# Perceiver block on one core: the opening loads of Wq, Wk and the first context cut smaller and reordered, with the opening transposes and splits

### Which function is being tuned?

```python
def _L0_xattn_ref(q, kv, Wq, Wk, Wv, Wo, bo):     # q = _layernorm(x), kv = ctx_512
    qh = (q @ Wq).reshape(B, N, NUM_HEADS, HEAD_DIM).transpose(0, 2, 1, 3)   # 16 heads of 64
    kh = (kv @ Wk).reshape(B, M, NUM_HEADS, HEAD_DIM).transpose(0, 2, 1, 3)
    vh = (kv @ Wv).reshape(B, M, NUM_HEADS, HEAD_DIM).transpose(0, 2, 1, 3)
    scores = jnp.einsum('bhnd,bhmd->bhnm', qh, kh) * scale
    attn = jax.nn.softmax(scores, axis=-1)
    out = jnp.einsum('bhnm,bhmd->bhnd', attn, vh)
    out = out.transpose(0, 2, 1, 3).reshape(B, N, INNER)
    return out @ Wo + bo
...
x = x + _L0_xattn_ref(_layernorm(x, axis=-1), ctx_512, ...)
x = x + _L0_attn_ref(_layernorm(x, axis=-1), L0_attn_k, L0_attn_v)
x = x + _L0_ffn_ref(_layernorm(x, axis=-1), ...)
```

### What does the change do?

The load of Wq is cut into a quarter, a quarter and a half, and that of Wk into two halves; the new order is x, quarter of Wq, first context, half of Wk, second quarter of Wq, other half of Wk, small loads, rest of Wq. TensorE runs 13 dummy transposes instead of 20, then turns the context and half of Wk ahead of the tokens. The tokens are turned, split and used in two halves, in a PSUM bank each; so are the first two query chunks. `query_keys(0)` takes the even heads of both chunks first. On ScalarE and VectorE the splits of Wq's third and fourth quarter come later (the fourth quarter's lo part inside the score loop, at g = 1), and the context's split comes earlier.

```diff
...
@@ -335,14 +337,19 @@
                 load_w2(e)
             sp.dma_start(x_sb[:, :, :], x.rearrange("(j b) s d -> (b s) j d", j=NJ)).then_inc(x_in, 16)
             wq_v = wq.rearrange("(c p) n -> p c n", p=P)
-            sp.dma_start(wq_sb[:, :, 0:BANK], wq_v[:, :, 0:BANK]).then_inc(wq_in[0], 16)
-            sp.dma_start(wk_sb[:, :], wk).then_inc(wk_in, 16)
             ctx_v = ctx_in.rearrange("b (p c) d -> b p c d", c=KC)
+            sp.dma_start(wq_sb[:, :, 0:256], wq_v[:, :, 0:256]).then_inc(wq_in[0], 16)
             sp.dma_start(ctx_in32[:, 0], ctx_v[0]).then_inc(ctx_ld[0], 16)
+            def key_weights(half):
+                cols = slice(BANK * half, BANK * (half + 1))
+                sp.dma_start(wk_sb[:, cols], wk[:, cols]).then_inc(wk_in[half], 16)
+            key_weights(0)
+            sp.dma_start(wq_sb[:, :, 256:BANK], wq_v[:, :, 256:BANK]).then_inc(wq_in[1], 16)
+            key_weights(1)
             sp.dma_start(rw_sb[:, :], router_w).then_inc(rw_in, 16)
             sp.dma_start(b1_sb[0:E * HC, :], b1.rearrange("e (m p) -> (e m) p", p=P)).then_inc(b1_in, 16)
             sp.dma_start(b1_sb[E * HC:E * HC + 2 * E, :], b2.rearrange("e (m p) -> (e m) p", p=P)).then_inc(b1_in, 16)
-            sp.dma_start(wq_sb[:, :, BANK:INNER], wq_v[:, :, BANK:INNER]).then_inc(wq_in[1], 16)
+            sp.dma_start(wq_sb[:, :, BANK:INNER], wq_v[:, :, BANK:INNER]).then_inc(wq_in[2], 16)
             sp.dma_start(bo_bc[:, :], bo.rearrange("(a d) -> a d", a=1).to_broadcast([P, D])).then_inc(bo_in, 16)
             sp.dma_start(ctx_in32[:, 1], ctx_v[1]).then_inc(ctx_ld[1], 16)
             sp.dma_start(v_sb.rearrange("p (i d) -> p i d", i=NB), bank_v.rearrange("(p i) d -> p i d", i=NB)).then_inc(v_in, 16)
@@ -552,41 +559,44 @@
                 for _ in range(n):
                     pe.transpose(dst[:, 0:P], ident[:, :], ident[:, :])
             pe.wait_ge(consts, 1)
-            keep_clock(20, bank(1, 1))
+            keep_clock(13, bank(1, 1))
+            turn_ctx(0)
+            def turn_wk(half):
+                pe.wait_ge(wk_in[half], 16)
+                for m in range(4 * half, 4 * half + 4):
+                    mm = pe.transpose(bank(1, 2 + half)[:, (m % 4) * P:(m % 4 + 1) * P], wk_sb[:, m * P:(m + 1) * P], ident[:, :])
+                mm.then_inc(wkT_ps, 1)
+            turn_wk(0)
             pe.wait_ge(normed, NJ)
             for c in range(DC):
                 for j in range(NJ):
-                    mm = pe.transpose(bank(0, 2)[:, (c * NJ + j) * P:(c * NJ + j + 1) * P], xn[:, j, c * P:(c + 1) * P],
-                                      ident[:, :])
-            mm.then_inc(xT_ps, 1)
+                    mm = pe.transpose(bank(0, 2 + c)[:, j * P:(j + 1) * P], xn[:, j, c * P:(c + 1) * P], ident[:, :])
+                mm.then_inc(xT_ps, 1)
             def queries(m, dst):
                 pe.wait_ge(wq_lo, m // 2 + 1)
                 for mm_ in (m, m + 1):
+                    to = dst[mm_ % 2] if m == 0 else dst[:, (mm_ % 2) * TOK:(mm_ % 2 + 1) * TOK]
                     for c in range(DC):
+                        if m == 0:
+                            pe.wait_ge(xT_ok, c + 1)
                         for ww, xw in PARTS:
-                            mm = pe.matmul(dst[:, (mm_ % 2) * TOK:(mm_ % 2 + 1) * TOK], wq_split[:, ww, c, mm_ * P:(mm_ + 1) * P],
+                            mm = pe.matmul(to, wq_split[:, ww, c, mm_ * P:(mm_ + 1) * P],
                                            xn_turned[:, xw, c, :], start=(c == 0 and ww + xw == 0), stop=(c == DC - 1 and ww == 1))
-                mm.then_inc(q_ps, 1)
+                    if m == 0:
+                        mm.then_inc(first_ps, 1)
+                if m:
+                    mm.then_inc(q_ps, 1)
             def query_keys(m, dsts):
-                for mm_ in (m, m + 1):
-                    for r in range(2):
+                for mm_, r in ((m, 0), (m + 1, 0), (m, 1), (m + 1, 1)) if m == 0 else ((m, 0), (m, 1), (m + 1, 0), (m + 1, 1)):
                         mm = pe.matmul(dsts[r].rearrange("p (b q s) -> p b q s", b=B, q=2)[:, :, mm_ % 2, :],
                                        wkT[64 * r:64 * r + 64, mm_, :], qhT[64 * r:64 * r + 64, mm_, :],
                                        start=True, stop=True)
                         if mm_ % 2:
                             mm.then_inc(qk_ps, 1)
-            def turn_wk(half):
-                for m in range(4 * half, 4 * half + 4):
-                    mm = pe.transpose(bank(1, 2 + half)[:, (m % 4) * P:(m % 4 + 1) * P], wk_sb[:, m * P:(m + 1) * P], ident[:, :])
-                mm.then_inc(wkT_ps, 1)
-            pe.wait_ge(wk_in, 16)
-            turn_wk(0)
+            queries(0, (bank(0, 0, TOK), bank(0, 1, TOK)))
             turn_wk(1)
-            pe.wait_ge(xT_ok, 1)
-            queries(0, bank(0, 0))
-            turn_ctx(0)
             pe.wait_ge(wkT_act, 1)
-            pe.wait_ge(q_act, 1)
+            pe.wait_ge(first_out, 2)
             query_keys(0, (bank(0, 2), bank(0, 3)))
             queries(2, bank(1, 2))
             def scores(g):
@@ -831,7 +841,7 @@
                     pe.transpose(bank(1, MISC)[:, 64:64 + E * HC + 2 * E], b1_sb[:, :],
                                  ident[0:E * HC + 2 * E, 0:E * HC + 2 * E]).then_inc(small_ps, 1)
                 if g == 1:
-                    pe.wait_ge(q_act, 2)
+                    pe.wait_ge(q_act, 1)
                     query_keys(2, (bank(1, TURN0), bank(1, TURN1)))
                     pe.wait_ge(small_ok, 1)
                     queries(4, bank(1, MISC))
@@ -923,23 +933,26 @@
                 act.mul(qt[:, 0, :, 2 * n:2 * n + 2, :], qk_banks[n].rearrange("p (b q s) -> p b q s", b=B, q=2),
                         HD ** -0.5 / WSCALE).then_inc(qk_hi, 1)
             def query_weights_hi(n):
-                act.wait_ge(wq_in[n // 2], 16)
+                act.wait_ge(wq_in[min(n, 2)], 16)
                 act.mul(wq_split[:, 0, :, 256 * n:256 * (n + 1)], wq_sb[:, :, 256 * n:256 * (n + 1)], WSCALE).then_inc(wq_hi, 1)
             query_weights_hi(0)
-            act.wait_ge(xT_ps, 1)
-            act.copy(xn_turned[:, 0], bank(0, 2).rearrange("p (c t) -> p c t", c=DC)).then_inc(xT_hi, 1)
+            copy_turned(0, ctxT[:, 0, 0, 0:BANK])
+            for c in range(DC):
+                act.wait_ge(xT_ps, c + 1)
+                act.copy(xn_turned[:, 0, c], bank(0, 2 + c, TOK)).then_inc(xT_hi, 1)
+            copy_turned(1, ctxT[:, 0, 0, BANK:KEYS])
             act.wait_ge(wkT_ps, 1)
             act.copy(wkT[:, 0:4, :], bank(1, 2)).then_inc(wkT_act, 1)
-            for n in range(1, 4):
-                query_weights_hi(n)
-            act.wait_ge(q_ps, 1)
-            act.copy(qhT[:, 0:2, :], bank(0, 0)).then_inc(q_act, 1)
-            for half in range(2):
-                copy_turned(half, ctxT[:, 0, 0, half * BANK:(half + 1) * BANK])
+            query_weights_hi(1)
+            for m in range(2):
+                act.wait_ge(first_ps, m + 1)
+                act.copy(qhT[:, m, :], bank(0, m, TOK)).then_inc(first_out, 1)
             qk_hi_part(0)
             qk_hi_part(1)
-            act.wait_ge(q_ps, 2)
+            query_weights_hi(2)
+            act.wait_ge(q_ps, 1)
             act.copy(qhT[:, 2:4, :], bank(1, 2)).then_inc(q_act, 1)
+            query_weights_hi(3)
             context_hi(0)
             context_hi(1)
             def x1_turned(j):
@@ -1157,8 +1170,11 @@
                 cols = slice(256 * n, 256 * (n + 1))
                 lo_part(wq_split[:, 1, :, cols], wq_split[:, 0, :, cols], wq_sb[:, :, cols], WSCALE).then_inc(wq_lo, 1)
             query_weights_lo(0)
-            dve.wait_ge(xT_hi, 1)
-            lo_part(xn_turned[:, 1], xn_turned[:, 0], bank(0, 2).rearrange("p (c t) -> p c t", c=DC)).then_inc(xT_ok, 1)
+            for c in range(DC):
+                dve.wait_ge(xT_hi, c + 1)
+                lo_part(xn_turned[:, 1, c], xn_turned[:, 0, c], bank(0, 2 + c, TOK)).then_inc(xT_ok, 1)
+            for half in range(2):
+                lo_turned(half, *(ctxT[:, 0, w, half * BANK:(half + 1) * BANK] for w in (1, 0)))
             query_weights_lo(1)
             dve.wait_ge(rw_in, 16)
             link(dve.tensor_reduce(rw_mean[:, :], rw_sb[:, :], AX.X, ALU.add))
@@ -1166,14 +1182,11 @@
             dve.tensor_scalar(rw_sb[:, :], rw_sb[:, :], rw_mean[:, 0:1], None, ALU.subtract).then_inc(rw_ok, 1)
             dve.wait_ge(wkT_ps, 2)
             dve.tensor_copy(wkT[:, 4:8, :], bank(1, 3)).then_inc(wkT_dve, 1)
-            query_weights_lo(2)
-            query_weights_lo(3)
-            for half in range(2):
-                lo_turned(half, *(ctxT[:, 0, w, half * BANK:(half + 1) * BANK] for w in (1, 0)))
             qk_lo_part(0)
             qk_lo_part(1)
+            query_weights_lo(2)
             def query_copy(n):
-                dve.wait_ge(q_ps, n + 1)
+                dve.wait_ge(q_ps, n)
```

(8 more changed lines are left out.)

### Where does the old version spend its time?

The page is one execution under the profiler, slowest core; times in us unless marked ns, Lnnn a source line. Parts: engine busy times, 40 slices in busy tenths (PEclk is TensorE's granted clock), DMA queues, the critical chain, the costliest instruction groups (busy, mean ns, idle before and its releaser), DMA issues.

```text
span 218.5 us, 5679 instructions
## 1 busy us (share of the span) xinstructions
PE 202.1 (93%) x2351; PEld 159.8 (73%) x2351; DVE 149.9 (69%) x264; ACT 146.6 (67%) x249; POOL 129.5 (59%) x100
## 2 busy tenths in 40 slices
PE   6889999999998987999999999999698999699993
PEld 6655557787776755777788869875486798699992
DVE  2689896866858584546787644879657979974402
ACT  2588788897977883765477799766545897842200
POOL 2039897899999999587745994056272157600000
PEclk9999999999999999999999999999889999979999
DMA  5993998999999999999969991951994200740001
GB/s 174 335 415 122 185 209 167 222 133 247 214 229 236 236 219 197 222 161 209 129 138 390 374 325 18 353 216 12 378 375 129 74 3 3 231 161 0 3 0 48
DMA packets 68601, 40.91 MB, mean 187 GB/s; under 512 B 54664, under 2 KB 64608, under 8 KB 68448
## 3 DMA queue, kind: packets, MB, share of 16 engines
q1 hardware_dynamic: 68576, 40.56, 74.0%
HBM read 26.66 MB, written 0.26 MB: 123 GB/s over the span
## 4 chain that ended last, share of the span: by engine, by line
PE 52%; DMA 13%; DVE 11%; POOL 8%; issue 8%; ACT 4%; SPq 2%; POOLq 1%; ACTq 0%
PE ps L605 15%; PE ps L640 12%; PE ps L792 7%; DMA region_t<-region 6%; DMA region_k<-in_L_ffn_w_dram 5%; PE ps L754 3%; POOL region_t L532 3%; PE ps L708 3%; DMA region_a<-in_L_xattn_Wq_dram 3%; POOL region_k L490 3%; PE ps L542 2%; DVE nmax L1290 2%; POOL region_x L494 2%; DVE wo_sb L1126 2%; DVE region_a L1126 2%
## 5 line engine op out<-in xcount | busy, mean ns | idle before, releaser
L1290 DVE TENSOR_REDUCE nmax<-ps 128x1 f32<-128x1024 f32 x32 | 39.1, 1221 | 20.0 <-PE ps L605 20.0
L640 PE MATMUL ps<-region_t,region_c 128*128 128x128 f16 x768 | 47.6, 219 | 2.9 <-DMA region_t<-region 1.5
L640 PEld LDWEIGHTS ps<-region_t,region_c 128*128 128x128 f16 x768 | 45.0, 98 | 6.8 <-DMA region_t<-region 1.7
L605 PE MATMUL ps<-region_x,region_q 128*128 128x512 f16 x192 | 46.5, 379 | 0.4 <-DVE region_q L1126 0.2
L460 POOL TENSOR_TENSOR region<-region_p,region 128x1024 f16<-128x1024 f32 x19 | 40.6, 2145 | 8.6 <-ACT region L956 8.3
L971 ACT ACTIVATE region_p<-ps,nbias 128x1024 f32<-128x1024 f32 x32 | 35.8, 1120 | 14.3 <-DVE nbias L1292 14.3
L605 PEld LDWEIGHTS ps<-region_x,region_q 128*128 128x128 f16 x192 | 17.4, 98 | 17.7 <-issue 1.3
L1128 DVE TENSOR_TENSOR region_t<-ps,region_t 128x512 f16<-128x512 f32 x34 | 22.1, 685 | 8.3 <-ACT region_t L917 4.5
L956 ACT CAST region<-region_p 128x1024 f16<-128x1024 f32 x18 | 18.8, 1046 | 4.8 <-DMA region_t<-region 3.7
L917 ACT CAST region_t<-ps 128x512 f16<-128x512 f32 x26 | 13.9, 587 | 6.2 <-PE ps L542 6.2
L532 POOL TENSOR_TENSOR region_t<-region_t 128x272 f16<-128x272 f32 x8 | 10.2, 1296 | 8.0 <-ACT region_t L1102 8.0
(11 more groups left out here) (207 smaller groups left out, 391.7 us busy)
## 6 DMA issues: line engine op xcount, KB each, us to landing
region_k<-in_L_ffn_w_dram SPq DMA_DIRECT2D x4, 1024.0 KB, 8.9
region_q<-in_L_ffn_w_dram SPq DMA_DIRECT2D x4, 1024.0 KB, 11.9
region_c<-in_L_ffn_w_dram SPq DMA_DIRECT2D x4, 1024.0 KB, 6.8
region<-in_L_ffn_w_dram SPq DMA_DIRECT2D x3, 1024.0 KB, 8.0
ctx_in<-in_ctx_dram SPq DMA_DIRECT2D x4, 512.0 KB, 5.5
region_k<-in_L_attn_v_dram SPq DMA_DIRECT2D x1, 2048.0 KB, 11.9
region<-in_L_attn_k_dram SPq DMA_DIRECT2D x4, 512.0 KB, 4.9
region_a<-in_L_xattn_Wq_dram SPq DMA_DIRECT2D x2, 512.0 KB, 5.2
```

The lines of the kernel that those rows point to most:

```text
L605: mm = pe.matmul(score_ps(g)[:, half * BANK:(half + 1) * BANK], qt[:, qw, b, 2 * t:2 * t + 2, :], ctxT[:, b % 2, cw, half * BANK:(half + 1 ...
L640: mm = pe.matmul(bank(1, PV)[:, q * P:(q + 1) * P], ctx_sb[:, b, cw, c], pT[:, g % TURNED, pw, c, :], start=(c == 0 and cw + pw == 0), sto ...
L1290: dve.tensor_reduce(nmax[:, g:g + 1], score_ps(g), AX.X, ALU.max, negate=True).then_inc(nmax_ok, 1)
```

### How long did it take before?

| | |
|---|---|
| time, median of 3 runs | 221.65 us (221.47 to 221.76) |
| time of the profiled execution | 220.55 us |
| its span | 218.5 us |
| TensorE busy | 202.1 us (93%) |
| VectorE busy | 149.9 us (69%) |
| ScalarE busy | 146.6 us (67%) |
| GpSimd busy | 129.5 us (59%) |
| mean granted TensorE clock | 0.983 of full |
| loaded first, up to the start of the scores | x 256 KB, Wq 1024 KB in two loads, Wk 512 KB, context 512 KB |

### Did it help?

Slower: a run takes 1.3% more time than it did.

| | before | changed |
|---|---|---|
| time, median of 18 runs each | 220.66 us (217.70 to 223.41) | 223.81 us (220.65 to 226.05) |
| ratio, 95% interval | | 1.0127 (1.0079 to 1.0174) |
| time of the profiled execution | 220.55 us | 221.26 us |
| its span | 218.5 us | 219.5 us |
| TensorE busy | 202.1 us (93%) | 200.2 us (91%) |

A forecast was written before the change was run, and what follows sets the result against it. TensorE was taken to bound the kernel from about 12 us: 0.3 us gained at the queries' copy, 0.3 lost at Wq's split, perhaps 0.2 from casts and halves, so about 0.2 us faster: 221.4 us, range 220.4 to 222.2.

The forecast's parts named there:

- What bounds the start: First score tiles: TensorE nearly gapless from about 12 us, so the gain is how much earlier queries times Wk starts.
- The wait that was removed: Before queries times Wk: ScalarE's 1.15 us scaling of two Wq quarters delayed the queries' copy; removing it gains at most 1.1 us.
- The landing of the context: Opening loads: the context, now at 1024 KB, should land near 6.7 us, between landings at 6.0 and 7.4.
- strongest way to the other side: Opening: context or Wk half lands 0.5 us later, TensorE starts no earlier, VectorE and GpSimd delays stay; 222.1 us.
- The split in the second tile: VectorE before the third maximum: splitting Wq's last quarter adds about 0.65 us where 0.37 was idle; 0.3 us lost.
- Finer halves, two casts behind the queries' copy: Opening: finer halves and moving two casts behind the query copy give perhaps 0.2 us more.

### Why was the prediction wrong?

It forecast 221.4 us (220.4 to 222.2), about 0.2 us faster. The change made the kernel 1.3% slower, 223.81 against 220.66 us. It had two causes. First, the tokens' transposes were put behind a context that lands late, and TensorE, idle until then, went on at half its clock: the first product of queries and Wk started 1.1 us later (13.17 against 12.04). Second, the split of Wq's last quarter was put in front of the third maximum on VectorE, and it and a small scaling before it ran longer beside GpSimd's work: another 1.2 us up to the third maximum (8.42 instead of 7.22 us behind the first scores). From there on the kernel ran 2.3 us behind, and 2.7 behind from the first value projection. With the old order on TensorE and the splits of Wq back ahead of the score loop, and all the rest of the change kept, it took 220.7 us against 221.2 of the kernel before at the same mean clock.

- **What bounds the start: right.** The prediction said that TensorE works almost without a gap from about 12 us on and that the change is worth what it brings forward there, as long as VectorE keeps up. In the kernel before and in every trace with the changed order on VectorE the first scores stand 2.60 us behind that product, and the delay at that point is carried on.
- **The wait that was removed: right, but it was bought back.** The bound of 1.1 us came from ScalarE's two scalings ahead of the queries' copy. With the tokens turned first as before, the product started at 11.32 instead of 12.04 although the context landed at 7.86, so 0.7 us were really there.
- **The landing of the context: mis-sized.** The prediction put it at 6.7 us, between two landings of the trace before. Seven traces with the new loads show 7.28 to 8.34. It was its strongest way to the other side ("context or Wk half lands 0.5 us later"), priced at 222.1 us. The prediction had the queries copied out near 11.7 us, 5.0 us behind a landing at 6.7; with the clock full it was 4.78 us. So of the 1.5 us by which the product missed 11.7, 0.6 are the landing and 1.1 the clock, less 0.2 that the chain was shorter. The order alone, with the clock full in both, is worth 1.3 us: the product started 4.78 us behind the context's transposes with the context first and 3.46 with the tokens first.
- **The clock: left out, and the step that failed.** The prediction priced the transposes and queries at the full clock and never looked at the cut from 20 to 13 dummy transposes. TensorE was idle from 4.94 to 7.28 us, and from 8.5 to 11.9 us its clock was 0.50 (1.2 GHz): the first queries took 2.19 instead of 1.48, the tokens' transposes 1.06 instead of 0.66. With 23 dummies instead of 13 the clock stayed at 1.00, the queries took 1.47, and the product came 1.1 us earlier counted from the context. The Trainium skill, "TensorE: Matmul & The Clock Gate", section "What's actually happening", has the throttled state as the default, which activity releases. The traces agree: the first 13 dummies took 0.23 us each and those added behind them 0.125, and in the two traces of the changed kernel the clock fell behind 2.35 and 2.54 us of idle time. It also fell behind 2.10 us in a trace with 23 dummies and a context that landed at 8.29, and not behind 1.33 us with a landing at 7.53.
- **The split in the second tile: the right place, the wrong size.** The prediction took 0.65 us for it and 0.3 us of loss. It took 1.16 us in four traces, where splits of the same size elsewhere took 0.68; GpSimd's cast beside it ended at 23.12 in the changed trace, and the split 0.54 us later. With a copy it made the third maximum wait 0.64 us longer behind TensorE's scores. The scaling of eight columns of b1T, whose code the change does not touch, grew from 0.58 to 1.14 us and held the scores of the third tile back by the same 0.56 us. It grew because ScalarE now scales Wq's last quarter right ahead of its cast of the context: that cast started 1.02 us behind the first scores instead of 0.47, and GpSimd's split behind it ended later too. The 0.64 and the 0.56 are the 1.2 us. With the old order on TensorE and Wq's splits back ahead of the loop b1T took 0.33 us, and the third maximum was back at 7.16 us. In the totals at the mean clock of 0.984 the moved splits are worth 0.3 to 1.3 us, by what else was put back with them. The Trainium skill, "SBUF — State Buffer", section "Who interferes with whom", describes a port pair that VectorE and GpSimd share: a VectorE operation in a two-port mode, which a scaling can enter, and a GpSimd operation lock each other out of it for a whole instruction, and a VectorE operation with two SBUF inputs contends with a GpSimd one that reads SBUF. b1T's 0.17, 0.33, 0.58, 1.14 and 1.98 us, each up to the end of a GpSimd operation, agree. That it is this lock and no other is read from the ends of the rows; no run took GpSimd's work away.
- **Finer halves, two casts behind the queries' copy: 0.2 us expected.** Not measured one by one. With TensorE's order and Wq's splits put back, all that is left of the change is worth 0.4 to 0.5 us at one clock, and the ratio to the kernel before (0.9949, 0.9891 to 1.0008) still holds no difference.

Open: 0.4 us of the 2.7, lost between the first attended tile (2.30 behind) and the first value projection (2.67 behind). In the chain of waits it is in the transposing DMAs and what feeds them (7.60 us against 7.47, from a maximum that ended later), and no run isolates it. Nor do the profiles say why the totals of one kernel spread over 5 us. At a recorded mean clock of 0.984 to 0.986 the changed kernel's totals lie in two groups, three at 221.2 to 222.1 us and nine at 223.8 to 224.8; an opening at half rate that the record does not cover, as in one trace, could set them apart, but no trace of the slower group was kept.

### What carries over to other kernels?

Before putting work that is ready behind work that still has to land, take the landing from a trace with that very order of loads, late cases included, and ask what the engine does until then: here a wait of 2.3 us cost another 1.1 us at half clock. Dummy work that bridges such a wait has to reach its late end: 23 dummies were enough for a landing at 7.53 us and not for one at 8.29. And an operation of VectorE on SBUF alone, moved next to busy GpSimd work, can last until the GpSimd operation ends, whatever its own duration.

### What did the runs show of the hardware that was not expected?

- The same 512 KB load of the context, behind the same two loads of 256 KB, landed between 7.3 and 8.3 us in seven traces. ScalarE's first scaling, behind the quarter of Wq, started anywhere from 4.32 to 6.11 us.
- A VectorE operation on 128 x 8 elements took from 0.17 to 1.98 us, by its place against GpSimd's operations.
- A trace's record of the clock begins with its first rise, and the views count the time before as full. With 23 dummies the first 13 took 0.23 us each and the rest 0.125, while the column read 1.00 throughout. In the trace of the changed kernel with Wq's splits put back ahead of the score loop the record begins at 12.6 us; there eight transposes took 1.97 us instead of 1.10. The duration of known work shows what the column does not.
